# Masked attention scores kept in PSUM: three score banks, and one bank for context and turned scales

**Profiler page.** How to read it: one execution, slowest core, us unless ns; L and a number is a source line. 1 busy time by engine, 2 the same in 40 slices (tenths; PEclk the granted TensorE clock), 3 DMA queues, 4 the chain that set the end, 5 groups by cost and what they waited for, 6 DMA issues and landing times.

```text
span 291.3 us, 4344 instructions; the slowest of 8 cores (286.3 to 291.3 us)
## 1 busy us (share of the span) xinstructions
PE 258.2 (89%) x1528; PEld 201.0 (69%) x1528; DVE 203.1 (70%) x401; ACT 159.1 (55%) x349; POOL 107.7 (37%) x98
## 2 busy tenths in 40 slices
PE   0298998799999899988399989999996999999996
PEld 0276985666575667885277565766895999879795
DVE  2689567799987925868958898933889577644232
ACT  2290731877786953634558687964753446563320
POOL 0196391994101082194800591074026304060000
PEclk9999999599999999999969999999999999999999
DMA  6947799997930006929992904003006553200001
GB/s 112 331 173 252 190 163 200 286 282 213 158 65 0 3 1 185 172 60 215 154 211 91 136 8 146 0 2 137 8 2 214 218 198 136 104 0 0 2 0 72
DMA packets 12117, 35.69 MB, mean 123 GB/s; under 512 B 1472, under 2 KB 4800, under 8 KB 9408
## 3 DMA queue, kind: packets, MB, share of 16 engines
q1 hardware_dynamic: 12096, 35.42, 49.1%
HBM read 25.46 MB, written 0.52 MB: 89 GB/s over the span
## 4 chain that ended last, share of the span: by engine, by line
PE 65%; DVE 12%; DMA 10%; ACT 6%; SPq 3%; issue 2%; DVEq 0%; ACTq 0%
PE ps L860 10%; PE ps L935 10%; PE ps L908 9%; PE ps L846 8%; PE ps L1025 7%; PE ps L1036 6%; PE ps L898 4%; DMA staged<-in_weights 4%; DMA packed_q<-queries 4%; DVE w L716 3%; DMA xh<-in_x 2%; PE ps L1076 2%; PE ps L1088 2%; PE ps L1057 2%; ACT tile L464 2%
## 5 line engine op out<-in xcount | busy, mean ns | idle before, releaser
L284 POOL TENSOR_TENSOR w<-staged,w 128x512 fp32r<-128x512 f32 x50 | 72.4, 1476 | 75.5 <-ACT w L417 63.7
L663 DVE CUSTOM_DVE_ANT_0 tile<-tile,away 128x512 f32<-128x512 f32 x64 | 55.3, 866 | 0.0
L464 ACT ACTIVATE tile<-tile,least 128x512 f32<-128x512 f32 x64 | 46.2, 722 | 9.4 <-DVE least L663 9.4
L477 ACT ACTIVATE pT<-ps 128x512 f32<-128x512 f32 x64 | 37.8, 592 | 23.9 <-PE ps L908 23.9
L655 DVE SCALAR_TENSOR_TENSOR tile<-ps,mask 128x512 f32<-128x512 f32 x64 | 43.5, 682 | 10.4 <-PE ps L898 10.4
L908 PE MATMUL ps<-ident,tile 128*128 128x128 f32 x256 | 41.9, 290 | 4.2 <-ACT tile L464 4.1
L908 PEld LDWEIGHTS ps<-ident,tile 128*128 128x128 f32 x256 | 32.7, 149 | 14.3 <-ACT tile L464 6.8
L846 PE MATMUL ps<-enc,w 128*128 128x512 f32 x96 | 36.1, 459 | 0.8 <-DVE keys L613 0.8
L417 ACT ACTIVATE w<-staged 128x512 fp32r<-128x512 f32 x52 | 28.4, 620 | 13.9 <-DMA staged<-in_weights 10.2
L898 PE MATMUL ps<-packed_k,packed_q 96*128 96x512 f32 x64 | 29.6, 467 | 6.0 <-DMA packed_q<-queries 4.2
L935 PE MATMUL ps<-pT,values 128*32 128x256 f32 x256 | 30.7, 382 | 0.1
(11 more groups left out here) (84 smaller groups left out, 351.9 us busy)
## 6 DMA issues: line engine op xcount, KB each, us to landing
staged<-in_weights SPq DMA_DIRECT2D x20, 1024.0 KB, 8.1
packed_k<-keys SPq DMA_DIRECT2D x24, 256.0 KB, 7.9
packed_q<-queries SPq DMA_DIRECT2D x24, 128.0 KB, 7.6
staged<-in_enc SPq DMA_DIRECT2D x1, 1024.0 KB, 7.2
bias_out<-in_rows SPq DMA_DIRECT2D x3, 256.0 KB, 8.3
xr<-in_x SPq DMA_DIRECT2D x2, 256.0 KB, 3.5
xh<-in_x SPq DMA_DIRECT2D x2, 256.0 KB, 7.2
bias_v<-in_rows SPq DMA_DIRECT2D x2, 256.0 KB, 9.0
```

What stands on the lines that cost most here:

```text
L284: pool.tensor_tensor(block_part(n, LO)[:, c], staged[:, n % STAGES, c], block_part(n, HI)[:, c].bitcast(F32), ALU.subtract).then_inc(w_lo[ ...
L464: act.activation(tile[:, u % TILES], tile[:, u % TILES], ACT.Exp, scale=-1.0, bias=least[:, u % TILES:u % TILES + 1], accum_out=rowsum[:, ...
L477: act.activation(pT[:, head % P_HEADS, :, t * P:(t + 1) * P], turn_bank(u).rearrange("p (k q) -> p k q", k=KT), ACT.Copy).then_inc(taken, 1)
L663: dve.tensor_tensor_reduce(out=tile[:, u % TILES], in0=tile[:, u % TILES], in1=away[:, t], scale=1.0, scalar=3.0e38, op0=ALU.add, op1=ALU.min,
```

**Old kernel.**

| what | value |
|---|---|
| time, median of 3 (range) | 294.11 us (293.63 to 295.71) |
| span of the profiled execution, slowest core | 291.3 us |
| spans of the eight cores | 286.3 to 291.3 us |
| TensorE (PE) busy | 258.2 us, 89% |
| VectorE (DVE) busy | 203.1 us, 70% |
| ScalarE (ACT) busy | 159.1 us, 55% |
| GpSimd (POOL) busy | 107.7 us, 37% |
| chain that ended last | PE 65%, DVE 12%, DMA 10%, ACT 6% |
| mask, L655, 64 times | 43.5 us, mean 682 ns; 10.4 us idle before it, for the scores of L898 |
| add and minimum, L663, 64 times | 55.3 us, mean 866 ns |

**Task.**

```python
scores = jnp.einsum('bhqd,bhkd->bhqk', q, k) / jnp.sqrt(jnp.float32(HD))
scores = scores * mask - 10000.0 * (1.0 - mask)
probs = jax.nn.softmax(scores, axis=-1)
return jnp.einsum('bhqk,bhkd->bhqd', probs, v)
```

**Patch.** The mask's product goes back to its own score bank in place of the SBUF tile; the add-and-minimum reads the bank and writes the tile. There are three score banks where there were two, and TensorE's wait before it writes a bank is on the add of three units back, not on the mask of two units back. The turned probabilities move to banks 3 and 4; the context and the turned scales, which had banks 4 and 5, share bank 5, each in its half, with waits that keep them apart in time. `scaled` gets two buffers. Some steps of the tail of a group are renumbered. The scratch of GpSimd's DMA descriptors, from which this kernel issues none, is made smaller.

```diff
--- before.py
+++ after.py
@@ -75,6 +75,7 @@
 UNITS = NH * QT
 GROUP = GH * QT
 TILES = 5
+SCORE_BANKS = 3
 GROUPS_IN = 2
 P_HEADS = 5
 SHARES = 2
@@ -82,8 +83,8 @@
 TAKE_LAG = 1
 
 
-INV_AT, SPREAD_AT, SCALE_AT, PV_AT, SCALE_TAKE_AT, CTX_AT, ROUND_AT, REST_AT = 2, 2, 5, (2, 8), 5, 8, 7, 10
-PV_END_AT = (1, 6)
+INV_AT, SPREAD_AT, SCALE_AT, PV_AT, SCALE_TAKE_AT, CTX_AT, ROUND_AT, REST_AT = 2, 2, 4, (5, 8), 1, 8, 7, 10
+PV_END_AT = (5, 7)
 STEPS = UNITS + REST_AT + 1
 
 
@@ -173,7 +174,7 @@
         cols = sb("cols", [P, sum(WIDTH.values())])
         ident = sb("ident", [P, P])
         spread = sb("spread", [P, QT, GH, HD])
-        scaled = sb("scaled", [P, R])
+        scaled = sb("scaled", [P, 2, R])
         least = sb("least", [P, TILES])
         rowsum = sb("rowsum", [P, 2, QT, GH])
         inv = sb("inv", [P, QT, GH])
@@ -206,11 +207,11 @@
         last_pT = part("last_pT", [P, 2, KT, R], F32R, 0)
 
         ps = ctx.enter_context(nc.psum_tensor("ps", [P, 8, S], F32))
-        score_bank = lambda i: ps[:, i % 2, :]
-        turn_bank = lambda i: ps[:, 2 + i % 2, :]
+        score_bank = lambda i: ps[:, i % SCORE_BANKS, :]
+        turn_bank = lambda i: ps[:, SCORE_BANKS + i % 2, :]
         norm_bank = lambda c: ps[:, 2 + c, :]
-        ctx_bank = ps[:, 4, 0:R]
-        scale_bank = ps[:, 5, 0:R]
+        ctx_bank = ps[:, 5, 0:R]
+        scale_bank = ps[:, 5, R:2 * R]
         work_bank = lambda o: ps[:, FIRST_BANKS[o] if o < len(FIRST_BANKS) else 6 + o % 2, :]
         mlp_bank = score_bank
 
@@ -301,9 +302,9 @@
             def cut_contexts(which, g):
 
                 pool.wait_ge(ctx_done, which * G + g + 1)
-                pool.tensor_copy(queries[:, g, HI], scaled[:]).then_inc(ctx_hi, 1)
+                pool.tensor_copy(queries[:, g, HI], scaled[:, g % 2]).then_inc(ctx_hi, 1)
                 pool.wait_ge(ctx_hi, which * G + g + 1)
-                pool.tensor_tensor(queries[:, g, LO], scaled[:], queries[:, g, HI].bitcast(F32), ALU.subtract)\
+                pool.tensor_tensor(queries[:, g, LO], scaled[:, g % 2], queries[:, g, HI].bitcast(F32), ALU.subtract)\
                     .then_inc(ctx_lo, 1)
 
             pool.memset(ident[:], 0.0).then_inc(zeroed, 1)
@@ -490,14 +491,14 @@
                     if g is not None:
 
                         act.wait_ge(scale_turned, which * G + g + 1)
-                        if which * G + g:
-                            act.wait_ge(ctx_lo, which * G + g)
-                        act.activation(scaled[:], scale_bank, ACT.Copy).then_inc(scale_done, 1)
+                        if which * G + g >= 2:
+                            act.wait_ge(ctx_lo, which * G + g - 1)
+                        act.activation(scaled[:, g % 2], scale_bank, ACT.Copy).then_inc(scale_done, 1)
                     if tail_group(i, ROUND_AT) == G - 1:
                         g = G - 1
 
                         act.wait_ge(ctx_done, which * G + g + 1)
-                        act.activation(queries[:, g, HI], scaled[:], ACT.Copy).then_inc(ctx_hi, 1)
+                        act.activation(queries[:, g, HI], scaled[:, g % 2], ACT.Copy).then_inc(ctx_hi, 1)
                     filling = filler_at(which, i, FILL_ROUND)
                     if filling == ("last_v", 0):
                         round_values(0)
@@ -648,11 +649,8 @@
             def apply_mask(which, i):
 
                 u, t = which * UNITS + i, i % QT
-                if u >= TILES:
-
-                    dve.wait_ge(turned, u - TILES + 1)
                 dve.wait_ge(scores, u + 1)
-                dve.scalar_tensor_tensor(tile[:, u % TILES], score_bank(u), -float(HD) ** -0.5, mask[:, t],
+                dve.scalar_tensor_tensor(score_bank(u), score_bank(u), -float(HD) ** -0.5, mask[:, t],
                                          ALU.mult, ALU.mult).then_inc(masked, 1)
 
             def add_away(which, i):
@@ -660,7 +658,10 @@
                 dve.wait_ge(masked, u + 1)
                 if i < QT:
                     dve.wait_ge(away_done, QT * which + t + 1)
-                dve.tensor_tensor_reduce(out=tile[:, u % TILES], in0=tile[:, u % TILES], in1=away[:, t], scale=1.0,
+                if u >= TILES:
+
+                    dve.wait_ge(turned, u - TILES + 1)
+                dve.tensor_tensor_reduce(out=tile[:, u % TILES], in0=score_bank(u), in1=away[:, t], scale=1.0,
                                          scalar=3.0e38, op0=ALU.add, op1=ALU.min,
                                          accum_out=least[:, u % TILES:u % TILES + 1]).then_inc(added, 1)
 
@@ -692,11 +693,11 @@
                     if g is not None:
                         dve.wait_ge(scale_done, which * G + g + 1)
                         dve.wait_ge(ctx_made, SHARES * (which * G + g + 1))
-                        dve.tensor_tensor(scaled[:], ctx_bank, scaled[:], ALU.mult).then_inc(ctx_done, 1)
+                        dve.tensor_tensor(scaled[:, g % 2], ctx_bank, scaled[:, g % 2], ALU.mult).then_inc(ctx_done, 1)
                     if tail_group(i, REST_AT) == G - 1:
                         g = G - 1
                         dve.wait_ge(ctx_hi, which * G + g + 1)
-                        dve.tensor_tensor(queries[:, g, LO], scaled[:], queries[:, g, HI].bitcast(F32), ALU.subtract)\
+                        dve.tensor_tensor(queries[:, g, LO], scaled[:, g % 2], queries[:, g, HI].bitcast(F32), ALU.subtract)\
                             .then_inc(ctx_lo, 1)
                     filling = filler_at(which, i, FILL_REST)
                     if filling == ("last_v", 0):
@@ -892,9 +893,9 @@
                 if i % GROUP == 0:
 
                     pe.wait_ge(group_in[g % GROUPS_IN], 16 * 2 * len(PASSES) * (g // GROUPS_IN + 1))
-                if u >= 2:
-
-                    pe.wait_ge(masked, u - 1)
+                if u >= SCORE_BANKS:
+
+                    pe.wait_ge(added, u - SCORE_BANKS + 1)
                 pe.matmul(score_bank(u), packed_q[:, g % GROUPS_IN, j, t * P:(t + 1) * P],
                           packed_k[:, g % GROUPS_IN, j], start=True, stop=True).then_inc(scores, 1)
 
@@ -913,7 +914,7 @@
                 pe.wait_ge(spread_done, which * G + g + 1)
                 if which * G + g:
 
-                    pe.wait_ge(scale_done, which * G + g)
+                    pe.wait_ge(ctx_done, which * G + g)
                 for t in range(QT):
                     mm = pe.transpose(scale_bank[:, t * P:(t + 1) * P], spread[:, t].rearrange("p j d -> p (j d)"),
                                       ident[:])
@@ -924,9 +925,7 @@
 
                 pe.wait_ge(taken, which * UNITS + g * GROUP + (share + 1) * GROUP // SHARES)
                 if share == 0:
-                    if which * G + g:
-
-                        pe.wait_ge(ctx_done, which * G + g)
+                    pe.wait_ge(scale_done, which * G + g + 1)
                     if g == 0:
                         pe.wait_ge(ready, ready_upto(number(f"{attention_name(which)}_v", KT - 1)))
                 for k in range(KT):
@@ -1135,7 +1134,7 @@
             "x": tiled(x[b][order]), "enc": tiled(enc[b].T), "mask_self": tiled(mask_self[0, 0][own][:, order]),
             "mask_cross": tiled(mask_cross[b, 0][own]), "weights": weights, "columns": columns, "rows": rows})
 
-    nc = bacc.Bacc("TRN2", target_bir_lowering=False, num_devices=CORES)
+    nc = bacc.Bacc("TRN2", target_bir_lowering=False, num_devices=CORES, dynamic_dma_scratch_size=1024)
     args = {name: nc.dram_tensor(f"in_{name}", v.shape, F32, kind="ExternalInput").ap() for name, v in arrays[0].items()}
     out = nc.dram_tensor("out", (P, QT, H), F32, kind="ExternalOutput").ap()
     build(nc, args, out)
```

**Estimate beforehand.** The prediction took attention to be bound by TensorE almost everywhere, except where GpSimd splits weights and VectorE is full. It summed 294.1 - 2.2 + 0.3 = 292.2 us, range 289.8 to 295.2.

**Outcome.** Change in run time: +0.56%.

The kernel after takes 296.41 us (median of 20 executions, 293.05 to 316.92), the kernel before 294.16 us beside it. The ratio is 1.0056, with a 95% interval of 1.0028 to 1.0083, which is about 1.6 us slower. In some executions of either kernel the cores of one die ran at a lower clock; the ratios leave those out, and so this ratio is smaller than that of the two medians. The profiled execution took 294.94 us by its own time.

The account below looks back on a forecast made before the run.

Parts of the forecast that it names:

- The add would stay near 0.68 us throughout: Add-and-minimum in attention: with one operand in PSUM it avoids the conflict with GpSimd, saving 12 us of VectorE's work.
- 2.2 us of gain on the path: Attention: 1.6 us of TensorE idle time removed, plus an estimated 0.6 us of waits hidden between overlapping records.
- The three stretches: Parts of attention where TensorE waits, idle for 0.52, 0.30 and 0.76 us, the last for VectorE's keys.
- 0.3 us for all that stands against it: Attention: allowance for score bank free one add later, scale copy closer behind TensorE, and contexts waiting for it.
- Writing the product to PSUM might lengthen the mask by 0.15 us: Rival, 64 masks: 10 us more VectorE work, perhaps a third reaching the end, 297.5 us; slower by over 1% given 0.12.

**Why the prediction was wrong.**

**The main cause.** The change made the kernel 0.56% slower, a ratio of 1.0056 or about 1.6 us. VectorE did get faster, but two new costs on TensorE took more than that back. First, TensorE comes to the third head group of self attention (at unit 16 of 32, a unit being a head and a tile of 128 queries) before the copies of its queries and keys have landed, which have 1 MB of weights ahead of them in the same queue: it waits 2.3 us on average over the cores (0.2 before), and on five of the six cores that wait for 1.9 us or more its clock falls to half during the wait or right after it. Issuing these copies before the weights took the kernel after from a ratio of 1.0056 to 0.9990. Second, context and turned scales share a bank, so the last group's context can no longer fill the time in which ScalarE finishes the exponents: from the last score to the last context it takes 1.37 us more in self attention and 0.48 us more in cross attention, on every core. Giving that context a bank of its own at the old steps, alone, gave 0.9986. With both, the kernel took 290.48 us, a ratio of 0.9897, and with both but the product in SBUF 294.59 us, 1.0038. Read as a sum, the two costs are 1.59%, the product in PSUM is worth 1.41% with them out of the way, and 0.38% is left for the rest of the change: 1.59 - 1.41 + 0.38 = 0.56%, each of the three known to 0.3 to 0.5 of a percent.

Point by point:

- *The add would stay near 0.68 us throughout, which is 12 us of VectorE's work.* Right. Its mean went from 866 to 681 ns, its longest from 1784 to 690 ns. The Trainium skill, page "SBUF — State Buffer", section "Who interferes with whom", says that a VectorE instruction with two SBUF inputs contends with a GpSimd instruction that reads SBUF, and one with at most one such input, outside the perf modes that use two ports, does not. The trace agrees: with the product in PSUM no add is long beside GpSimd, and with it put back to SBUF the mean is 879 ns. GpSimd's own subtractions went from 1476 to 1388 ns.
- *2.2 us of gain on the path, read from TensorE's idle time in three stretches of one core.* In the kernel as changed the product in PSUM was worth 0.69%, or 2.0 us (1.0056 against 1.0125 with it put back alone), which is near this; but part of what it gives was lost there in the wait for the copies. As the size of the gain 2.2 us was too small. With the two new costs repaired, the product in PSUM in place of SBUF was worth 4.1 us (0.9897 against 1.0038). The three stretches began at 57 us, and left out the start of the pass. Units 0 to 8 of self attention alone took a median of 10.8 us before and 9.5 after; the first 16 units together went from 25.2 to 21.7 us with the wait for copies taken out. The core that was read was also unlike the others: in its first 8 units TensorE waited 3.4 us for ScalarE's exponents (1.3 us on average over the cores) and ran at half clock for 6.8 us, some of it in the first of the three stretches, whose clock was 0.92; and in units 8 to 16 it waited for VectorE's mask for only 0.5 us, against 2.0 us on average.
- *0.3 us for all that stands against it: the later release of a score bank, the scales, the contexts that wait for them.* This is the step that failed. The later release of the bank cost little as far as the trace tells: in units 8 to 16 TensorE waited 0.4 us for an add after, where it waited 2.0 us for a mask before; no run changed it alone. But the moved steps were priced as waits behind a busy TensorE, and not where the pass runs out of other work: with the first block of the last group's context moved by four steps, TensorE waited 0.87 us before the last transposes where it had not waited at all. With the last context early and in a bank of its own again, and nothing else changed, the kernel took 0.70% less, 2.1 us where 0.3 us had been allowed.
- *Nothing was said of the transfers.* That was the second step that failed, a term put at nothing: all that VectorE gives was taken to reach the end, up to what TensorE idles. In the kernel before, the copies of the third head group landed 24.4 us into the pass on average, and TensorE needed them at 25.2 (median): by core the slack was from -1.6 to 3.4 us, 0.9 in the median, and 3.5 us were being taken out ahead of it. The copies themselves came no sooner, 25.1 us into the pass. Issuing them ahead of the weights, and nothing else, took 0.66% off the kernel after, 1.9 us.
- *The clock was in no term.* After the 4.2 us wait of core 2 the mean granted clock from 69 to 80 us was 0.69, which has stretches at 1.2 in place of 2.4 GHz; it was 1.00 in this stretch before, and 1.00 with the copies early. Over the cores TensorE was at half clock for 4.3 us of self attention after, 1.3 before and 0.4 with the copies early, so by an estimate from these the early copies saved about 1.9 us by the clock ((4.3 - 0.4) / 2) and 2.1 us of wait, against 3.4 us measured over the pass; the two overlap where TensorE waits at half clock. Not all of this is the copies' doing: of the 4.3 us, 3.0 began during the wait or up to 1.2 us after it, on five of the six cores that waited 1.9 us or more, while the sixth, with 2.0 us, kept its clock. The other 1.3 us fell on the two cores that hardly waited, and began 7.3 us into the pass on one of them and 9.3 and 22.9 us into it on the other. The Trainium skill, page "TensorE: Matmul & The Clock Gate", section "HAM oscillation — how this bites in real kernels", describes waits for transfers that throttle TensorE again; the trace agrees on five of those six cores.
- *Writing the product to PSUM might lengthen the mask by 0.15 us and give 297.5 us.* It came out near that time, but not in that way: the mask went from 682 to 695 ns, which is 0.8 us of VectorE's work in all 64, and putting the product back to SBUF made the kernel slower still (1.0125).
- *Range 289.8 to 295.2 us.* Too narrow on the slow side, since the moved schedule was allowed no more than a few tenths, and the transfers nothing.

What stays open: with both repairs but the product in SBUF the kernel is still 0.38% above the kernel before. Self attention takes 63.8 us there where it took 63.4, and cross attention 67.2 where it took 65.9 (means). TensorE waits for exponents 1.8 us in units 8 to 16 of self attention and 2.1 us in cross attention on every core, where before it waited 2.0 and 0.7 us for the mask. In self attention ScalarE itself waits 3.1 us in these units for VectorE's adds, so this is VectorE's pace, met one engine later. Why it costs more than before is not shown: no run takes apart the third bank, the other moved steps, the second buffer and the smaller scratch. In cross attention TensorE also waits for the copies of the second head group, 3.7 us before, 4.6 after and 4.0 with both repairs; no run moved these.

**What to carry to other kernels.**

When an engine is sped up in one stretch, write down when each transfer lands and when it is first needed, and look for those with less slack than the gain: here 0.9 us of slack in the median core against 3.5 us. A bank that is shared to pay for another is to be priced where the pipeline drains and not only where it is full. And read idle time on all cores from the start of the stage: a single core can hide the cost behind another wait.

**What the runs showed of the hardware that was not expected.**

- VectorE writes to PSUM at nearly the speed at which it writes to SBUF: a mean of 695 against 682 ns for 128x512 f32 with one operand from PSUM and one from SBUF.
- The conflict with GpSimd is stronger in effect than the add's mean of 866 ns tells. It stretched single adds up to 1784 ns, and beside GpSimd's work VectorE did 16 instructions in 9 us with the product in SBUF, and 23 or 24 with it in PSUM.
- The same six copies of a head group (three of 256 KB, three of 128 KB) landed 25.1 us into the pass when issued behind a load of 1 MB, and 22.2 us into it when issued ahead of that load, though they were issued at the same time, 9.3 and 9.2 us into the pass (means).
